# Causal mask of the second score pass moved from TensorE to GpSimd, with a new order of steps on every engine

## The chip, the cores and the metric

The kernel runs on one core of a Trainium2 chip. The metric is the device time of one execution in microseconds, as the median of several runs. The engines are TensorE (PE in the profile, PEld for its weight loads), VectorE (DVE), ScalarE (ACT), GpSimd (POOL) and SyncE (SP), which here only issues transfers.

## The reference

Two gated residual blocks over 64 batches of 128 tokens with 128 channels (x), and a context of 77 tokens with 96 channels:

```python
x = x + tanh(g_xattn) * xattn(layernorm(x), ctx)     # 16 heads of 8, 77 keys, softmax, then a ReLU MLP of 256
x = x + tanh(g_ffn) * ffn(layernorm(x))
# ffn: causal self-attention, 16 heads of 8, then a mixture of experts
h = rms(x) ; q, k = rms(heads(h @ wq.T)), rms(heads(h @ wk.T)) ; v = heads(h @ wv.T)
scores = where(tril, q @ k.T / sqrt(8), -inf) ; attn = softmax(scores)
x = x + (attn @ v) @ wo.T        # channels below 32 left unchanged
out = x + sum over the top 2 of 4 experts of weight * expert(rms(x))
```

## The kernel before

**Groups and stages.** Four batches form a group, so there are 16 groups. A group goes through stage X (attention to the context), stage S (causal self-attention and the gate of the experts) and stage M (the four experts). Each stage is cut into named steps, such as `X.w2`, `S.hT` or `S.s2.1.0` (the last two numbers are the batch of the group and the half of the heads).

**The order.** A table `ORDER` gives each engine one list of steps. Every engine runs its list once per turn t, and a step written `S.hT+2` works in turn t on group t-2. So in the middle of the run each engine repeats its whole list once per group, in order, with several groups in flight; at the start and the end of the run only part of the list is active. The number behind @ is the PSUM bank; steps of the scores and of the wide experts take two banks. A TensorE step waits until the last step in its bank was read out by ScalarE or VectorE.

**Stage S, attention.** The scores are made twice. The first pass, `S.s1` (line 907), has queries as rows; VectorE takes the maximum of each row (`nmaxS`, line 695). The maxima go through `S.nm`, a transpose `S.nmT` (line 914) and a DMA `S.nmD` into the stacked operands. The second pass, `S.s2` (line 923), has keys as rows and the maximum already subtracted; ScalarE writes its exponentials to `prob_s` (line 535), and `S.pv` (line 936) multiplies them by the values. Two batches fit in `prob_s`, so the exponentials of batch b wait until `pv` of batch b-2 has read.

**The mask.** The stacked operands carry the coarse part of the mask, which sets keys of the second half against queries of the first half far below. The remaining triangles of the two 64x64 diagonal blocks are added by `hide`: four TensorE matmuls of 64x256 bf16 (line 887) after each `S.s1` and each `S.s2` step, 8 + 8 steps per group.

**The steps from X to S.** These matter below. `X.w1.0`, `X.w1.1` (line 973) are read by ScalarE (`hx`, line 543). `X.w2` (line 979) needs both. VectorE turns its result into `x` (line 744) and then takes its statistics (`S.ln`, line 610). GpSimd waits for that `x` before it writes `xb` of the next group (line 419), then runs `S.hn`: eight small operations and four of 128x128 (lines 440 to 461). TensorE transposes `hn` (`S.hT`, line 874). After it come `S.qk`, `S.sq`, `S.qkn` (VectorE's rms of q and k), `S.tk`, `S.tq` and the puts of the stacked operands to `S.s1`.

**Other TensorE steps.** Lines 1038, 1044 and 1050 are the wide expert matmuls, 1031 their outputs, 957 and 961 `X.xk` and `X.xv`, 954 `X.xq`, 991 and 997 `S.qk` and `S.v`, 1007 `S.wo`.

Of the kernel before, what the change touches and what calls it, by code (L numbers as in the profile page):

```python
# [61 lines left out]
def columns(parts):
    at, out = 0, {}
    for name, n in parts:
# [8 lines left out]
    "PE": """  # L73
        S.pv.2+4@3 M.e3.out+5@2 X.s2.1.0+2@5 X.s2.1.1+2@3 S.pv.3+4@1 X.pv.0+2@0 X.s2.2.0+2@5 X.s2.2.1+2@3 X.pv.1+2@7
        X.s2.3.0+2@0 M.e0.up+5@5 X.pv.2+2@4 X.s2.3.1+2@0 X.xnT+1@7 S.wo+4@3 X.pv.3+2@4 X.xq+1@2 M.e2.l3+5@0
        S.s1.0.0+3@5 S.s1.0.1+3@3 M.e0.out+5@7 M.e2.out+5@6 M.e1.out+5@2 X.w1.0+2@0 S.s1.1.0+3@6 X.w1.1+2@5
        S.s1.1.1+3@3 S.s1.2.0+3@1 S.xfT+4@0 X.w2+2@5 M.e2.l1+4@6 X.xv+1@1 S.s1.2.1+3@2 X.s1.0.0+1@6 M.e1.w1+4@4
        S.s1.3.0+3@6 S.s1.3.1+3@1 M.e3.down+4@0 S.gate+4@7 X.s1.0.1+1@4 S.v+3@1 X.s1.1.0+1@6 S.hT+2@0 S.nmT+3@3
        X.s1.1.1+1@1 X.s1.2.0+1@6 X.s1.2.1+1@4 S.qk.0+2@0 S.qk.1+2@2 X.s1.3.0+1@0 X.s1.3.1+1@3 M.e2.l2+4@6 X.nmT+1@4
        M.e3.up+4@1 M.e1.w2+4@4 S.s2.0.0+3@6 S.s2.0.1+3@0 S.s2.1.0+3@2 X.xk@6 S.s2.1.1+3@4 S.pv.0+3@7 S.s2.2.0+3@0  # L80
        S.s2.2.1+3@2 S.pv.1+3@5 S.s2.3.0+3@0 X.s2.0.0+1@2 S.tk+2@4 S.tq+2@7 X.s2.0.1+1@0 S.s2.3.1+3@5""",
    "ACT": """
        S.qk.1+2 S.sq+2 M.e2.l2+4 X.nmT+1 M.e3.up+4 S.ge+4 S.s2.0.0+3 S.s2.0.1+3 S.s2.1.0+3 X.hi.k S.s2.1.1+3
        S.s2.2.0+3 S.s2.2.1+3 S.s2.3.0+3 X.s2.0.0+1 S.hi.k+2 X.s2.0.1+1 S.s2.3.1+3 S.hi.q+2 X.s2.1.0+1 X.s2.1.1+1
        X.s2.2.0+1 X.s2.2.1+1 X.s2.3.0+1 X.s2.3.1+1 X.xnT M.e0.up+4 S.ss+3 X.hi.q M.e2.l3+4 X.w1.0+1 X.w1.1+1 S.xfT+3
        M.e2.l1+3 X.xv M.e1.w1+3 M.e3.down+3 S.v+2 S.hT+1 S.nmT+2 S.qk.0+1""",
# [1035 lines left out]
```

## Time and profile before

| what | value |
|---|---|
| median of 3 runs | 1049.65 us (1049.45 to 1052.02) |
| the profiled execution's own time | 1051.16 us |
| its span, first to last instruction | 1049.3 us |
| TensorE matmul busy | 989.8 us, 94% |
| VectorE busy | 729.1 us, 69% |
| ScalarE busy | 600.0 us, 57% |
| GpSimd busy | 332.7 us, 32% |
| matmuls of the mask, line 887 | 1024, 77.8 us busy |

The busy time of matmuls counts each from its start to its modelled end, and neighbours overlap; what a step adds to TensorE is the distance from its start to the start of the next one. Everything else in the table is plain.

### The profile page before, as it was taken

To read this page: it belongs to the slowest core of one execution; us is meant where nothing else is said; L and a number is where in the kernel's file an instruction comes from. 1 tells how busy PE (TensorE), PEld (TensorE's weight loads), DVE (VectorE), ACT (ScalarE), POOL (GpSimd) and SP (SyncE) were. 2 spreads that over 40 slices of the span, in tenths; PEclk is the share of its full clock that TensorE was granted. 3 is DMA by queue.
4 is the path that set the end of the run, shared out by engine and by line. 5 is a ranking of instruction groups with operands and counts; after the bars stand their busy time and mean duration, and the time that the engine had idled before them with its cause. 6 is when DMAs were issued, how large, how long until landed. Compare 5 with 4: busy or idle time off the path is not lost.

```text
span 1049.3 us, 30429 instructions
## 1 busy us (share of the span) xinstructions
PE 989.8 (94%) x12228; PEld 655.0 (62%) x12228; DVE 729.1 (69%) x1749; ACT 600.0 (57%) x835; POOL 332.7 (32%) x621
## 2 busy tenths in 40 slices
...
GB/s 164 31 51 111 19 110 29 111 19 99 38 73 50 46 93 19 110 29 74 50 65 73 24 115 19 94 44 70 53 41 97 20 111 13 63 12 62 12 12 11
DMA packets 68419, 61.33 MB, mean 58 GB/s; under 512 B 13109, under 2 KB 63925, under 8 KB 68149
## 3 DMA queue, kind: packets, MB, share of 16 engines
...
## 4 chain that ended last, share of the span: by engine, by line
PE 85%; DVE 6%; ACT 5%; issue 3%; SPq 1%; DMA 0%; POOL 0%; DVEq 0%; ACTq 0%; POOLq 0%
PE psum L936 13%; PE psum L1031 11%; PE psum L1038 10%; PE psum L1050 10%; PE psum L923 6%; PE psum L907 6%; PE psum L887 5%; PE psum L874 4%; PE psum L973 3%; PE psum L991 3%; PE psum L979 3%; PE psum L1044 2%; PE psum L997 2%; PE psum L954 2%; ACT L589 2%
## 5 line engine op out<-in xcount | busy, mean ns | idle before, releaser
L695 DVE TENSOR_REDUCE nmaxS<-psum 128x8 f32<-128x1024 f32 x128 | 151.8, 1219 | 41.7 <-PE psum L887 41.4
L535 ACT ACTIVATE prob_x<-psum 77x1024 f32<-77x1024 f32 x128 | 125.3, 1017 | 54.1 <-PE psum L923 54.1
L1050 PE MATMUL psum<-xfT,lw 128*128 128x512 f32 x288 | 141.2, 609 | 1.7 <-ACT xfT L586 1.7
L535 ACT ACTIVATE prob_s<-psum 128x1024 f32<-128x1024 f32 x128 | 124.3, 1024 | 4.1 <-PE psum L887 3.9
L695 DVE TENSOR_REDUCE nmaxX<-psum 128x8 f32<-128x616 f32 x128 | 97.1, 794 | 34.0 <-PE psum L907 30.6
L1031 PE MATMUL psum<-lw,act_e 128*128 128x96 f32 x768 | 95.7, 278 | 0.0
L1031 PEld LDWEIGHTS psum<-lw,act_e 128*128 128x128 f32 x768 | 89.7, 192 | 6.1 <-issue 4.2
L856 DVE SCALAR_TENSOR_TENSOR fin<-psum,wts,fin 128x96 f32<-128x96 f32 x256 | 62.9, 309 | 35.4 <-PE psum L1031 33.2
L543 ACT ACTIVATE hx<-psum,b1e 128x512 f32<-128x512 f32 x32 | 22.0, 687 | 108.3 <-PE psum L973 108.3
L1050 PEld LDWEIGHTS psum<-xfT,lw 128*128 128x128 f32 x288 | 49.6, 189 | 45.8 <-issue 38.3
L887 PE MATMUL psum<-cw 64*64 64x256 bf16 x1024 | 77.8, 294 | 0.0
L936 PE MATMUL psum<-prob_x,v_x 77*32 77x128 f32 x2048 | 75.7, 293 | 1.2 <-ACT prob_x L535 1.0
L400 POOL TENSOR_SCALAR x_small<-x_mv 128x4 f32<-128x4 f32 x16 | 3.1, 193 | 227.0 <-DVE x_mv L615 227.0
L470 POOL TENSOR_SCALAR xl<-x,s_small 128x128 f32<-128x128 f32 x64 | 27.6, 445 | 146.9 <-DVE fin L805 146.9
L598 ACT ACTIVATE act_e2a<-psum 128x1024 f32<-128x1024 f32 x32 | 32.8, 1024 | 66.0 <-PE psum L1050 42.4
L936 PE MATMUL psum<-prob_s,v_s 128*32 128x128 f32 x2048 | 69.2, 276 | 0.6 <-ACT prob_s L535 0.6
L936 PEld LDWEIGHTS psum<-prob_x,v_x 77*32 77x32 f32 x2048 | 58.0, 117 | 16.1 <-issue 11.8
L907 PEld LDWEIGHTS psum<-stackTSk,stackTSq 62*128 62x128 bf16 x1024 | 29.1, 95 | 59.8 <-issue 48.9
L598 ACT ACTIVATE act_e<-psum 128x1024 f32<-128x1024 f32 x48 | 49.1, 1023 | 29.1 <-PE psum L1050 18.4
L598 ACT ACT_TABLE_LOAD x49 | 62.9, 1283 | 0.9
L713 DVE STREAM_TRANSPOSE rawX<-psum 128x256 f32<-128x256 f32 x64 | 28.2, 441 | 48.3 <-PE psum L936 48.3
L713 DVE STREAM_TRANSPOSE rawS<-psum 128x256 f32<-128x256 f32 x64 | 28.4, 445 | 47.0 <-PE psum L936 46.9
...
## 6 DMA issues: line engine op xcount, KB each, us to landing
...
```

Of the source, the lines that this page charges most:

```text
L535: sc.activation(prob[stage][0:n, b % 2, u, :], src[0:n, :], ACT.Exp, scale=SCALE).then_inc(taken[stage, step], 1)
L598: sc.activation(to, src, ACT.Silu if step == ("e1", "w1") else ACT.Gelu).then_inc(taken[stage, step], 1)
L695: dve.tensor_reduce(nmax[stage][:, b, :, 4 * u:4 * u + 4], src.rearrange("n (p c) -> n p c", p=2)[:, :, 0:4 * n] .rearrange("n p (i m) -> ...
L713: dve.transpose(raw[stage][:, b].rearrange("n k u c -> n u k c"), src[:, 0:256].rearrange("n (u k c) -> n u k c", u=UNITS, c=32)).then_inc ...
L856: ins = dve.scalar_tensor_tensor(out=fin[:, b, MASKED:DIM], in0=src[:, b * KEPT:(b + 1) * KEPT], scalar=wts[:, b * EXPERTS + e:b * EXPERTS ...
L887: ins = pe.matmul(heads[:, :, HALF * c:HALF * (c + 1)], half16[r:r + HALF, :], c_(name)[r:r + HALF, :], start=False, stop=True, skip_group ...
L907: ins = pe.matmul(dst[:, p * 512 + i * keys:p * 512 + (i + 1) * keys], q[r:r + BOUND, j, b * P:(b + 1) * P], k[r:r + BOUND, j, b * keys:(b ...
L923: ins = pe.matmul(dst[0:keys, p * 512 + i * P:p * 512 + (i + 1) * P], k[r:r + ROWS, j, b * keys:(b + 1) * keys], q[r:r + ROWS, j, b * P:(b ...
L936: ins = pe.matmul(dst[32 * i:32 * i + 32, u * P:(u + 1) * P], v_nat[stage][0:keys, b * PAIRS + 4 * u + i, 32 * p:32 * p + 32], prob[stage] ...
L1031: ins = pe.matmul(dst[:, b * KEPT:(b + 1) * KEPT], act[src][:, c, b * P:(b + 1) * P], l_(name)[:, c * KEPT:(c + 1) * KEPT], start=c == 0, ...
L1038: ins = pe.matmul(dst[:, c * GT:(c + 1) * GT], l_(f"e2_{what}")[:, k * 256 + c * P:k * 256 + (c + 1) * P], act[src][:, k, :], start=k == 0 ...
L1050: ins = pe.matmul(dst[:, c * GT:(c + 1) * GT], w[:, c * P:(c + 1) * P], xfT[:], start=True, stop=True)
```

## The change

`hide` is no longer called after `S.s2`, and its constant `later_row` is gone. In its place each `S.s2` step gets a step `S.mask.b.u` on GpSimd: once ScalarE has written the exponentials, one `affine_select` of 128x1024 float32, in place in `prob_s`, sets those of later keys to zero. `S.pv` waits for the masks of its batch, through the counter `s_pm`, and not for the exponentials themselves. The first pass keeps its mask on TensorE. The lists of all engines are new.

```diff
-CONSTS = [("ident", 128), ("half_ident", HALF), ("later_key", 4 * HALF), ("later_row", 4 * HALF)]
+CONSTS = [("ident", 128), ("half_ident", HALF), ("later_key", 4 * HALF)]
...
     "POOL": """
-        S.lo.k+3 S.lo.q+3 X.lo.k+1 S.xf+4 X.lo.q+1 S.xl+3 X.xb+1 S.hn+2 X.xn""",
+        S.lo.k+3 S.lo.q+3 S.xf+4 X.lo.k+1 X.lo.q+1 S.xl+3 S.mask.0.0+3 X.xb+1 S.mask.0.1+3 S.hn+2 S.mask.1.0+3
+        S.mask.1.1+3 S.mask.2.0+3 S.mask.2.1+3 S.mask.3.0+3 S.mask.3.1+3 X.xn""",
...
+                elif (stage, kind) == ("S", "mask"):
+                    _, b, u = step
+                    pool.wait_ge(taken["S", ("s2", b, u)], now.use("S", ("s2", b, u)))
+                    waits_alone(pool)
+                    pv = prob["S"][:, b % 2, u, :].rearrange("m (i n) -> m i n", i=8)
+                    pool.affine_select(out=pv, in_=pv, compare_op=ALU.is_ge, fill=0.0, base=0,
+                                       pattern=[[0, 8], [1, TOKENS]], channel_multiplier=-1
+                                       ).then_inc(sems["s_pm"], 1)
...
-                                            start=stage == "X" or i == 0, stop=stage == "X", skip_group_check=True)
-                    if stage == "S":
-                        ins = hide(dst, "later_row")
+                                            start=True, stop=True)
...
-                        after(now, (stage, step), ("S", ("v",)), ("S", ("s2", b, 0)), ("S", ("s2", b, 1)))
+                        after(now, (stage, step), ("S", ("v",)))
+                        pe.wait_ge(sems["s_pm"], now.at("s_pm", 2 * b + 2))
```

The lists themselves say little to a reader, so here are two places of the program as each engine sees it. On TensorE, before the change, the last rows between `X.w2` and the transpose of `hn` (`X.w2`, an expert step, `X.xv` and one `S.s1` step stand ahead of them):

```order
L907 MATMUL psum<-stackTXk,stackTXq 128x77 x8
L1050 MATMUL psum<-xfT,lw 128x512 x2
L907 MATMUL psum<-stackTSk,stackTSq 128x128 x8
L887 MATMUL psum<-cw 64x4x64 x4
L907 MATMUL psum<-stackTSk,stackTSq 128x128 x8
L887 MATMUL psum<-cw 64x4x64 x4
L1050 MATMUL psum<-xfT,lw 128x512
L1016 MATMUL psum<-lw,xfT 128x4 x4
L907 MATMUL psum<-stackTXk,stackTXq 128x77 x8
L997 MATMUL psum<-lw,hT 128x128 x4
L907 MATMUL psum<-stackTXk,stackTXq 128x77 x8
L874 MATMUL psum<-ew,hn 128x128 x4
```

And after the change, everything from `X.w2` (line 987 there) to the same transpose (line 883 there; 932 is the second pass, 916 the first, 944 `pv`, 1058 an expert):

```order
L987 MATMUL psum<-ew,hx 128x128 x8
L932 MATMUL psum<-stackTSq,stackTSk 128x128 x8
L969 MATMUL psum<-ew,yT 77x128 x4
L932 MATMUL psum<-stackTSq,stackTSk 128x128 x16
L1058 MATMUL psum<-xfT,lw 128x512 x2
L916 MATMUL psum<-stackTXk,stackTXq 128x77 x16
L944 MATMUL psum<-prob_s,v_s 32x128 x16
L916 MATMUL psum<-stackTXk,stackTXq 128x77 x8
L932 MATMUL psum<-stackTSq,stackTSk 128x128 x8
L916 MATMUL psum<-stackTXk,stackTXq 128x77 x32
L883 MATMUL psum<-ew,hn 128x128 x4
```

Three expert and gate steps, `S.v` and three masked first-pass steps have left this stretch; four second-pass steps, one `pv` and four more first-pass steps of stage X (8 matmuls each) have come in.

On GpSimd, before the change, the same place, from `xb` to `hn`:

```order
L419 TENSOR_TENSOR xb<-x_in,b2g 128x512
L440 TENSOR_SCALAR s_small<-s_mv 128x4
L442 TENSOR_SCALAR s_small<-s_mv 128x4
L444 TENSOR_TENSOR s_small<-s_small,half 128x4
L446 TENSOR_TENSOR s_small<-s_small 128x4
L448 TENSOR_TENSOR s_small<-s_small,s_mv 128x4
L450 TENSOR_SCALAR s_small<-s_small 128x4
L452 TENSOR_TENSOR s_small<-s_small,half 128x4
L454 TENSOR_TENSOR s_small<-s_small 128x4
L461 TENSOR_SCALAR hn<-x,s_small 128x128 x4
```

And after it, to the masks behind `hn`:

```order
L420 TENSOR_TENSOR xb<-x_in,b2g 128x512
L478 AFFINE_SELECT prob_s<-prob_s 128x1024
L441 TENSOR_SCALAR s_small<-s_mv 128x4
L443 TENSOR_SCALAR s_small<-s_mv 128x4
L445 TENSOR_TENSOR s_small<-s_small,half 128x4
L447 TENSOR_TENSOR s_small<-s_small 128x4
L449 TENSOR_TENSOR s_small<-s_small,s_mv 128x4
L451 TENSOR_SCALAR s_small<-s_small 128x4
L453 TENSOR_TENSOR s_small<-s_small,half 128x4
L455 TENSOR_TENSOR s_small<-s_small 128x4
L462 TENSOR_SCALAR hn<-x,s_small 128x128 x4
L478 AFFINE_SELECT prob_s<-prob_s 128x1024 x6
```

One mask has come between `xb` and the small operations of `hn`, another stands ahead of `xb`, and six follow `hn` in a row.

## Rows read from the trace of the kernel before

**Rows 1.** The page, busy us (share of the span) and instructions of each engine

```profile
PE 989.8 (94%) x12228; PEld 655.0 (62%) x12228; DVE 729.1 (69%) x1749; ACT 600.0 (57%) x835; POOL 332.7 (32%) x621
```

**Rows 2.** Stretches: length, busy us (instructions) PE, PEld, DVE, ACT, POOL; clock, DMA, GB/s

```profile
208.46:870.03 661.57, 659.74 (x8406) 438.14 (x8406) 499.05 (x1200) 408.56 (x572) 219.47 (x418) 1.00 0.22 61
...
60.00:120.00 60.00, 43.22 (x478) 29.36 (x478) 38.00 (x76) 19.56 (x27) 22.71 (x45) 0.66 0.22 60
```

**Rows 3.** The chain that ended last, pieces on `X.w2`: start us, us, what

```profile
148.31 1.78 PE psum L979 x16
...
208.46 1.78 PE psum L979 x16
...
870.03 1.78 PE psum L979 x16
...
929.15 1.78 PE psum L979 x16
```

**Rows 4.** TensorE's timeline, second pass: start us, us, engine, line, out<-in [idle <-releaser]

```profile
471.54 0.40 PE L923 MATMUL psum<-stackTSq,stackTSk 64*128 64x128 bf16 x8
471.87 0.30 PE L887 MATMUL psum<-cw 64*64 64x256 bf16 x4
472.10 0.40 PE L923 MATMUL psum<-stackTSq,stackTSk 64*128 64x128 bf16 x8
```

**Rows 5.** Timeline of all engines, first group, `X.w2` to `S.hT`

```profile
56.13 2.05 PE L979 MATMUL psum<-ew,hx 128*128 128x128 f32 x16 [0.78 <-ACT hx L543]
...
58.22 0.75 DVE L744 SCALAR_TENSOR_TENSOR x<-psum,tg,xb 128x512 f32<-128x512 f32 x1 [5.70 <-PE psum L979]
...
59.11 1.26 POOL L419 TENSOR_TENSOR xb<-x_in,b2g 128x512 f32<-128x512 f32 x1 [4.69 <-DVE x L744]
...
66.31 1.09 PE L874 MATMUL psum<-ew,hn 128*128 128x128 f32 x4 [4.56 <-issue]
```

**Rows 6.** TensorE's timeline, a middle turn, `X.w2` and `S.hT`

```profile
448.87 1.95 PE L979 MATMUL psum<-ew,hx 128*128 128x128 f32 x16
...
460.61 0.66 PE L874 MATMUL psum<-ew,hn 128*128 128x128 f32 x4
```

**Rows 7.** Groups by form on GpSimd: count, busy us, mean ns, idle before

```profile
L470 POOL TENSOR_SCALAR xl<-x,s_small 128x128 f32<-128x128 f32 x64 | 27.6, 445 | 146.9 <-DVE fin L805 146.9
...
L486 POOL TENSOR_SCALAR xf<-xl,r_small 128x128 f32<-128x128 f32 x64 | 22.5, 370 | 3.8 <-POOL r_small L479 3.3 <-PE psum L1038 0.5
...
L427 POOL CAST midSq<-leftSq 128x512 bf16<-128x512 f32 x16 | 9.8, 610 | 0.0
...
L440 POOL TENSOR_SCALAR s_small<-s_mv 128x4 f32<-128x4 f32 x16 | 3.1, 193 | 0.7 <-DVE s_mv L615 0.5
```

**Rows 8.** Timeline of all engines at `X.w1.1` and the second half of `hx`

```profile
506.33 1.13 PE L973 MATMUL psum<-attTX,ew 128*128 128x512 f32 x2
...
507.49 0.69 ACT L543 ACTIVATE hx<-psum,b1e 128x512 f32<-128x512 f32 x1 [0.93 <-PE psum L973]
```

**Rows 9.** Groups by form: first-pass maxima of stage S, ScalarE's table loads

```profile
L695 DVE TENSOR_REDUCE nmaxS<-psum 128x8 f32<-128x1024 f32 x128 | 151.8, 1219 | 41.7 <-PE psum L887 41.4
...
L598 ACT ACT_TABLE_LOAD x49 | 62.9, 1283 | 0.9
```

**Rows 10.** Timeline of all engines, second turn of the fill, `X.nmT` to the puts

```profile
74.49 0.22 PE L914 MATMUL psum<-cw,nmax_partsX 128*128 128x128 bf16 x1 [2.10 <-DVE nmax_partsX L708]
...
78.89 0.65 PE L923 MATMUL psum<-stackTXq,stackTXk 64*77 64x128 bf16 x8 [3.52 <-DMA stackTXq<-nmaxTX]
...
79.80 2.02 PE L874 MATMUL psum<-ew,nat 128*128 128x128 f32 x8 [0.26 <-DVE nat L790]
...
90.72 0.61 SPq L325 DMA_DIRECT2D stackTSq<-loSq  x1
```

**Rows 11.** Line 724 by tile: duration ns min/median/max, first and last start us, form

```profile
L724 DVE TENSOR_TENSOR attX<-rawX,rsumX x16: 691/691/693, 49.1 to 915.9; 128x512 f32<-128x512 f32 x16
L724 DVE TENSOR_TENSOR attS<-rawS,rsumS x16: 691/878/1290, 135.1 to 1008.0; 128x512 f32<-128x512 f32 x16
```

More of the change, by code:

```diff
@@ L73 @@
     "PE": """
[L74 to L78, printed above, removed]
@@ L79 @@
-        X.s1.1.1+1@1 X.s1.2.0+1@6 X.s1.2.1+1@4 S.qk.0+2@0 S.qk.1+2@2 X.s1.3.0+1@0 X.s1.3.1+1@3 M.e2.l2+4@6 X.nmT+1@4
-        M.e3.up+4@1 M.e1.w2+4@4 S.s2.0.0+3@6 S.s2.0.1+3@0 S.s2.1.0+3@2 X.xk@6 S.s2.1.1+3@4 S.pv.0+3@7 S.s2.2.0+3@0
-        S.s2.2.1+3@2 S.pv.1+3@5 S.s2.3.0+3@0 X.s2.0.0+1@2 S.tk+2@4 S.tq+2@7 X.s2.0.1+1@0 S.s2.3.1+3@5""",
+        S.s2.2.1+4@5 S.s2.3.0+4@3 S.qk.0+3@7 S.qk.1+3@0 S.pv.1+4@2 X.nmT+2@7 S.s2.3.1+4@0 M.e3.up+5@5 M.e2.l3+5@3
+        S.pv.2+4@2 X.xk+1@1 S.pv.3+4@6 S.tk+3@5 S.tq+3@2 X.s2.0.0+2@0 M.e3.out+5@7 S.v+3@4 M.e0.out+5@6 S.wo+4@5
@@ new lines @@
+        M.e1.w2+5@2 M.e2.out+5@0 X.s2.0.1+2@2 X.s2.1.0+2@6 X.s2.1.1+2@4 M.e1.out+5@1 X.xnT+1@0 X.s2.2.0+2@2 X.pv.0+2@7
+        X.pv.1+2@5 S.xfT+4@0 S.s1.0.0+3@1 X.s2.2.1+2@6 S.s1.0.1+3@4 M.e3.down+4@0 S.s1.1.0+3@2 S.s1.1.1+3@6
+        M.e2.l1+4@4 S.s1.2.0+3@0 X.s2.3.0+2@2 S.s1.2.1+3@6 S.s1.3.0+3@4 S.gate+4@1 X.s2.3.1+2@0 S.s1.3.1+3@2 X.xq+1@7
+        X.pv.2+2@4 X.pv.3+2@1 S.nmT+3@6 M.e0.up+4@2 M.e2.l2+4@5 X.w1.0+2@0 X.w1.1+2@7 S.s2.0.0+3@1 X.w2+2@4
+        S.s2.0.1+3@6 X.xv+1@0 S.s2.1.0+3@3 S.s2.1.1+3@0 M.e1.w1+4@6 X.s1.0.0+1@4 X.s1.0.1+1@0 S.pv.0+3@3 X.s1.1.0+1@4
@@ L82 @@
+        S.s2.2.0+3@0 X.s1.1.1+1@6 X.s1.2.0+1@3 X.s1.2.1+1@6 X.s1.3.0+1@3 S.hT+2@0 X.s1.3.1+1@1""",
     "ACT": """
[L83 to L86, printed above, removed]
+        S.nmT+3 S.ge+4 M.e0.up+4 M.e2.l2+4 X.w1.0+2 X.w1.1+2 S.s2.0.0+3 S.s2.0.1+3 X.xv+1 S.s2.1.0+3 S.s2.1.1+3
@@ L87 @@
+        M.e1.w1+4 S.s2.2.0+3 S.hT+2 S.s2.2.1+3 S.qk.0+2 S.qk.1+2 S.sq+2 S.s2.3.0+3 X.nmT+1 S.s2.3.1+3 M.e3.up+4 X.hi.k
+        S.hi.k+2 M.e2.l3+4 S.hi.q+2 S.v+2 X.s2.0.0+1 S.ss+3 X.s2.0.1+1 X.s2.1.0+1 X.s2.1.1+1 X.xnT X.s2.2.0+1 S.xfT+3
+        X.s2.2.1+1 M.e3.down+3 M.e2.l1+3 X.s2.3.0+1 X.s2.3.1+1 X.hi.q""",
     "DVE": """
-        X.w2+2 S.ln+2 X.s1.0.0+1 S.s1.2.1+3 S.s1.3.0+3 S.s1.3.1+3 S.gate+4 S.nm+3 X.s1.0.1+1 X.s1.1.0+1 X.s1.1.1+1
-        X.s1.2.0+1 X.s1.2.1+1 S.g1+4 X.s1.3.0+1 X.s1.3.1+1 X.nm+1 S.qkn+2 M.e1.w2+4 X.ln X.r.k S.pv.0+3 S.pv.1+3
```

14 lines of the change are left out of this document (8 added, 6 removed).

## The prediction, written before the changed kernel was run

> **What bounds the kernel now.** I read the busy shares first, to see that TensorE alone is near its limit at 94%, with GpSimd at 32% [rows 1]. Then I cut the span where the chain that ended last passes `X.w2`, the only step I need as a clock. It starts at 56.13 us for the first group [rows 5], after two more turns at 148.31, then at 208.46, and eleven turns later at 870.03, the last at 929.15 [rows 3]. So the span of 1049.3 splits into 56.1 + 92.2 (two turns) + 60.15 + 661.6 (eleven turns) + 59.1 + 120.15. A middle turn is 661.57 / 11 = 60.14 us, and in those turns TensorE is busy for 659.74 of 661.57 us at a granted clock of 1.00 [rows 2]. There is no wait to remove there: only less work on TensorE, or new waits, move the turn.
>
> **What is removed.** In the second pass a mask call starts at 471.87 and the next step at 472.10, and the eight score matmuls ahead of it take 0.33 [rows 4]. Other calls in that turn give 0.23 or 0.24, so a call adds 0.235 us to TensorE, less than the busy time of its rows because neighbours overlap. Eight calls a group leave: 1.9 us. The turn's start-to-start distances in the timeline sum to 60.04; without the eight calls they sum to 58.2 in any order, give or take 0.2 for steps that change neighbours.
>
> **What is added, and its price.** GpSimd gets eight `affine_select` of 128x1024 a group. The trace has none. The cast of 512 columns against an operation of 4 is (610 - 193) / 508 = 0.82 ns a column [rows 7], which gives 0.19 + 0.84, some 1.05 us: the low end, a pure copy. The `xf` form, one input and two operations, is (370 - 193) / 124 = 1.43 ns a column [rows 7], which gives 0.19 + 1.46 = 1.65 us. The `xl` form, (445 - 193) / 124 = 2.03 ns [rows 7], gives 2.3 us, the high end. I take 1.65, since a select that computes its own predicate has one input and more than one operation. Below nothing is excluded, since no mask stood on GpSimd before. In sum that is 13 us more of GpSimd per turn on top of 219.47 / 11 = 20 [rows 2]: far from its limit as a total. What counts is where they stand.
>
> The Trainium skill (GPSIMD Engine Reference, Elementwise, side-by-side cycle accounting) puts a tight loop without data-dependent branches at 1.8 cycles an element at best, 768 ns for 512; by it a mask would be an estimated 1.54 us, and the sum below would be about 1.5 us lower. No run here shows that yet.
>
> **The wait that I expect: `S.hT`.** In the first group nothing else was in the way, and the chain reads: `X.w2` starts 56.13, `x` on VectorE 58.22, `xb` on GpSimd 59.11, which waited for `x`, and after the small operations and `hn` the transpose starts at 66.31, after TensorE had stood still for 4.56 [rows 5]. That is 10.2 us, and all of it is dependency. In a middle turn of before, TensorE has other work for 460.61 - 448.87 = 11.74 us [rows 6], so nothing is waited for. The new order has less there. Going by the distances in the same timeline, 6.35 us of steps leave this stretch (`M.e2.l1` 1.72, three masked `S.s1` 1.70, `M.e3.down` 0.96, `S.gate` 0.88, `S.v` 1.09) and 3.3 come in (four `S.s2` 1.34, `pv` 1.0, four `X.s1` 0.96): 8.7 us. And the chain gets longer, since one mask now stands between `xb` and the small operations: 10.2 + 1.65 = 11.85. So TensorE waits 3.15 us in each turn. Even with a mask that costs nothing it would wait 1.5. Behind `S.hT` stand `S.qk` and everything else of the turn, up to the next `X.w2`; so the turn closes on itself and the wait is paid every time.
>
> A second constraint at the same place would hold TensorE almost as long without `hn`: seven of the eight `X.s1` steps now follow each other, in banks that VectorE must first read one after the other. Chaining them from the first `X.s1` brings the seventh to 1.7 us behind its unhindered place. It hides under the 3.15.
>
> **Smaller waits.** `X.w2` needs `hx`, which is ready 507.49 + 0.69 - 506.33 = 1.85 us after `X.w1.1` starts [rows 8]. The new order leaves only 0.99 + 0.335 between them: 0.5 us. `X.s2.3.1` wants the bank of `S.gate`, whose copy stands on VectorE behind a 1.2 us maximum: 0.3 us. `pv.1` needs two masks behind `hn`, 3.3 us, and TensorE reaches it 3.4 us after `S.hT` starts: nothing at 1.65, but 1.4 us at 2.3. `pv.2` and `pv.3` stand behind the expert steps of 1.8 and 3.5 us, which hide their masks; at 2.3 `pv.3` waits 0.6. ScalarE's list now changes function eight times a turn against four, 5.1 us more of table loads at 1.283 [rows 9], on an engine that is busy 408.56 / 11 = 37 of 60 us [rows 2]; the one between `M.e1.w1` and `S.s2.2.0` ends just as `hn` does, so I cost it at nothing. If `hn` came earlier, it would be the next to hold `S.hT`.
>
> Middle turn: 58.2 + 3.15 + 0.5 + 0.3 = 62.15 us, 2.0 more than before.
>
> **Start and end.** In the fill few steps are active, and the chain of one group sets the time. In the new order `X.w2` of the next group stands behind all of the first pass, `S.nmT` and the first `S.s2`; before, it stood behind five of eight first-pass steps. For group 0: `tk` at 79.80, and the last put is issued at 90.72 [rows 10] and landed an estimated 3 us later, since `X.nmT` took 4.4 to be copied, sent and used [rows 10], at 93.7; eight maxima at 1.22 [rows 9] and their first 0.6 to 103.8; `S.nm` 0.7; `nmT` to the second pass 78.89 - 74.49 = 4.4 [rows 10], 109.1; `X.w2` at 109.5. That is 53.4. The next turn: 11.85 to `hT`, 10.6 to `tk`, 13.9 to the landed put, 15.4 as above: 51.8. Together 105.2 against 92.2. At the end the new lists leave 94.3 us of TensorE work behind the last `X.w2`, where the old ones had 110.2 for 120.15 us. But the chain of group 15 is longer than that work: 53 to its second pass, 28 to `xfT`, then 25.4 of expert steps in a row and about 5 of copies, last output and store: 111.5.
>
> Sum: 56.1 + 105.2 + 12 x 62.15 + 60 + 111.5 = 1078.6, against 1049.3: 29 us more. Added to the median of 1049.65 it is 1079 (the profiled execution itself took 1051.16). With the mask at 1.05 the turn is 61.55 and the span 1071; at 2.3 the turn is 64.8 and the span 1113.
>
> **Rivals.**
> Faster: TensorE does not wait at `S.hT`. Then the turn is 58.2 + 0.5, and with fill turns of 49 the sum is 56.1 + 98 + 704 + 57 + 111 = 1026. For it speaks that TensorE has no idle time now, so that every removed call counts. It turns on one number, the distance from `X.w2` to `S.hT`: it decides once the chain is under 8.7 us, and the shortest seen is 10.2. Chance 0.13.
>
> About the same: the mask is nearly free and the fill is as long as before. Turn 58.2 + 1.5 + 0.8 = 60.5, sum about 1049.3 + 13 x 0.4 - 9 (the shorter end) = 1046 to 1055. Chance 0.09 within the bound below.
>
> VectorE and GpSimd hold each other up. `attS` and `attX` are the same operation on the same shape; `attX` never meets GpSimd and takes 691 to 693 ns, `attS` does and takes 878, up to 1290 [rows 11]. The chain of `S.qkn` has nine operations with two inputs in SBUF, and in the new order it runs under four or five masks; `S.tk` comes some 1.5 to 2.5 us after it. If each mask holds one operation for its whole length, `nat` is 3 to 4 us late and TensorE waits some 1.5 us at `S.tk`: turn 63.65, sum 1098. The Trainium skill (SBUF — State Buffer, Who interferes with whom) says that a VectorE instruction with two SBUF inputs and a GpSimd instruction that reads SBUF exclude each other for the whole instruction; by that rule the rows on `attS` should show the full overlap, and the extra 0.19 us is only part of it. Chance 0.22.
>
> The clock: the stretch from 60 to 120 us ran at 0.66 [rows 2], with a wait of 4.56 us near its start [rows 5]. A wait of 3 us in every turn could cost the clock for part of each turn; `S.qk` and `pv` there took about twice their time. With 3 us of a turn at half speed the sum is about 1115. Chance 0.06.
>
> The removed calls give nothing back, because weight loads they covered come into view: 1.9 us a turn more, 1103. Chance 0.03.
>
> **How the numbers follow.** The forecast itself, a wait at `S.hT` and a span of 1071 to 1113, has 0.47; with the rivals above it on the slow side, slower has 0.78. A measurement of this kernel can't tell less than about 0.3%, or 3 us, from no change. Faster 0.13, same 0.09, slower 0.78. The predicted time is 1079. The range goes from 1048, the near-free mask, to 1113, which leaves out the faster case and the worst of the slow ones.
>
> **What would show it.** Right: the turn between two `X.w2` at about 62 us; TensorE idle some 3 us before the transpose of `hn`; GpSimd with a mask of 1.1 to 2.3 us between `xb` and the small operations; line 887's successor with 512 matmuls. Wrong: a turn under 60, `S.hT` less than 10 us behind `X.w2`, masks under 1 us, or a wait at `pv` or `tk` in place of the one at `S.hT`. The whole would be wrong if the lists give another step order than I read, or if a step outside this stretch holds the turn.

## The result and the profile after

The changed kernel takes 1135.34 us (median of 4 runs, 1132.84 to 1140.98) against 1050.42 us for the kernel before on the same chip: ratio 1.0814, 95% interval 1.0769 to 1.0859. It is slower, as forecast, but by 85 us and not by 29; the time lies outside the range of 1048 to 1113.

The page of the profile after, the shares of the engines and the group of the masks, to be read against [rows 1, 7]:

```profile
PE 1010.7 (89%) x11716; PEld 674.0 (59%) x11716; DVE 784.5 (69%) x1749; ACT 687.2 (61%) x891; POOL 494.0 (44%) x749
...
L478 POOL TENSOR_SCALAR_AFFINE_SELECT prob_s<-prob_s 128x1024 f32<-128x1024 f32 x128 | 138.3, 1098 | 106.4 <-ACT prob_s L544 104.9
```

TensorE has 512 matmuls fewer and is busy 21 us longer. A mask costs 1.10 us on GpSimd, near the low end of the bounds.

`X.w2` starts at 56.72, 112.08 and 175.04 us, twelve turns later at 949.95 and for the last time at 1015.85 in a span of 1134.8. So the parts are 56.7 + 118.3 (fill) + 12 x 64.58 + 65.9 + 118.95, where the forecast had 56.1 + 105.2 + 12 x 62.15 + 60 + 111.5. A middle turn of the changed kernel on TensorE, from `X.w2` to the transpose of `hn`, against [rows 6]:

```profile
499.62 2.02 PE L987 MATMUL psum<-ew,hx 128*128 128x128 f32 x16 [0.54 <-ACT hx L552]
...
503.68 0.40 PE L932 MATMUL psum<-stackTSq,stackTSk 64*128 64x128 bf16 x8 [0.34 <-ACT v_x L580]
...
507.84 0.40 PE L932 MATMUL psum<-stackTSq,stackTSk 64*128 64x128 bf16 x8 [0.20 <-DVE nmaxX L704]
508.07 0.31 PE L916 MATMUL psum<-stackTXk,stackTXq 62*128 62x77 bf16 x8
508.90 0.31 PE L916 MATMUL psum<-stackTXk,stackTXq 62*128 62x77 bf16 x8 [0.52 <-DVE rawS L722]
509.59 0.31 PE L916 MATMUL psum<-stackTXk,stackTXq 62*128 62x77 bf16 x8 [0.37 <-DVE nmaxX L704]
510.29 0.37 PE L916 MATMUL psum<-stackTXk,stackTXq 62*128 62x77 bf16 x8 [0.39 <-DVE nmaxX L704]
511.24 1.09 PE L883 MATMUL psum<-ew,hn 128*128 128x128 f32 x4 [0.57 <-POOL hn L462]
```

The transpose stands 11.62 us behind `X.w2`; the forecast said 11.85. But there is no single wait of 3.15 at the transpose. Behind `X.w2` there are six, 2.4 us in all, and all but the last are for banks that ScalarE and VectorE have yet to read out. On GpSimd, the chain of the forecast stands nearly as it was drawn, with one mask between `xb` and the small operations. The mask ahead of `xb`, which the forecast costed at nothing, holds `xb` for some 0.4 us: it starts 3.43 us behind `X.w2`, against 3.02 in the kernel without these masks (below). The rows:

```profile
501.98 1.10 POOL L478 TENSOR_SCALAR_AFFINE_SELECT prob_s<-prob_s 128x1024 f32<-128x1024 f32 x1 [1.78 <-ACT prob_s L544]
503.05 1.26 POOL L420 TENSOR_TENSOR xb<-x_in,b2g 128x512 f32<-128x512 f32 x1
504.27 1.09 POOL L478 TENSOR_SCALAR_AFFINE_SELECT prob_s<-prob_s 128x1024 f32<-128x1024 f32 x1
505.34 0.19 POOL L441 TENSOR_SCALAR s_small<-s_mv 128x4 f32<-128x4 f32 x1
...
509.35 1.74 POOL L462 TENSOR_SCALAR hn<-x,s_small 128x128 f32<-128x128 f32 x4 [0.24 <-POOL s_small L455]
```

What the sum did not hold is in the granted clock, the first number behind POOL, in short stretches of the same turn (columns as in [rows 2]):

```profile
504.00:508.00 4.00, 3.80 (x70) 2.17 (x68) 1.72 (x3) 3.95 (x5) 3.51 (x9) 1.00 0.33 97
508.00:510.00 2.00, 1.01 (x32) 0.62 (x28) 2.00 (x4) 1.99 (x2) 1.68 (x4) 1.00 0.03 8
510.00:512.00 2.00, 1.13 (x12) 0.91 (x12) 1.65 (x3) 0.13 (x1) 2.00 (x4) 0.61 0.00 0
512.00:514.00 2.00, 2.00 (x27) 1.53 (x26) 1.23 (x2) 1.52 (x2) 2.00 (x3) 0.50 0.00 0
514.00:516.00 2.00, 2.00 (x6) 1.57 (x5) 1.71 (x10) 0.60 (x2) 1.37 (x2) 0.50 0.00 0
516.00:518.00 2.00, 2.00 (x33) 1.26 (x34) 0.00 (x0) 0.80 (x3) 0.00 (x0) 0.69 0.00 0
518.00:520.00 2.00, 2.00 (x24) 1.01 (x16) 1.39 (x2) 2.00 (x4) 0.00 (x0) 1.00 0.00 0
```

TensorE is about half busy for 4 us, the clock falls to the lower of its two levels, 1.2 GHz, in the second half of them, and it comes back some 6 us later. In that time the transpose takes 1.09 us where it took 0.66 [rows 6]; with `S.qk` and two score steps behind it the loss is some 2.6 us. So this turn reads 58.2 + 3.55 (all waits that the timeline shows in it, those of 0.36 at `X.s2.3.1` and 0.26 at the transposes of `nat` among them) + 2.6 = 64.35; 64.66 was measured. The clock falls at this place in every turn, in some for a shorter time: the mean of the 8 us behind `X.w2` + 10 is 0.57 to 0.58 in eight of thirteen turns and 0.79 in five.

One turn of the twelve is 68.3 us long. There the clock also fell at a second place, behind the wait of 0.36 us for the copy of the gate at 355.99 us:

```profile
304.38:372.70 68.32, 64.71 (x732) 42.51 (x733) 50.19 (x115) 43.49 (x57) 31.08 (x48) 0.90 0.22 60
...
355.00:367.00 12.00, 11.64 (x99) 6.60 (x99) 8.22 (x19) 5.32 (x8) 0.00 (x0) 0.58 0.23 60
```

### The profile page after: what moved, and what is told of

The parts are those of the page before. It is cut to its first block, busy times and chain, and to the rows that moved or that the text cites. A ratio compares the mean times of both kernels' runs of the same rounds, so it can differ in the third digit from the quotient of the medians.

```text
span 1134.8 us, 29828 instructions
## 1 busy us (share of the span) xinstructions
PE 1010.7 (89%) x11716; PEld 674.0 (59%) x11716; DVE 784.5 (69%) x1749; ACT 687.2 (61%) x891; POOL 494.0 (44%) x749
## 4 chain that ended last, share of the span: by engine, by line
PE 59%; DVE 15%; POOL 9%; ACT 8%; issue 8%; SPq 1%; DMA 0%; POOLq 0%; DVEq 0%; ACTq 0%
PE psum L1039 10%; PE psum L1058 10%; PE psum L944 6%; PE psum L1046 6%; PE psum L999 5%; PE psum L932 4%; PE psum L883 4%; DVE nmaxS L704 3%; PE psum L916 3%; PE psum L981 3%; PE psum L896 2%; POOL prob_s L478 2%; ACT prob_s L544 2%; PE psum L962 2%; ACT L544 2%
## 5 line engine op out<-in xcount | busy, mean ns | idle before, releaser
L478 POOL TENSOR_SCALAR_AFFINE_SELECT prob_s<-prob_s 128x1024 f32<-128x1024 f32 x128 | 138.3, 1098 | 106.4 <-ACT prob_s L544 104.9
L1058 PE MATMUL psum<-xfT,lw 128*128 128x512 f32 x288 | 148.5, 635 | 2.1 <-ACT act_e2b L607 1.1
L428 POOL CAST midXq<-leftXq 128x512 bf16<-128x512 f32 x16 | 9.7, 609 | 313.7 <-DVE leftXq L691 313.7
L544 ACT ACTIVATE prob_s<-psum 128x1024 f32<-128x1024 f32 x128 | 128.4, 1022 | 9.3 <-PE psum L932 7.7
L704 DVE TENSOR_REDUCE nmaxX<-psum 128x8 f32<-128x616 f32 x128 | 94.2, 788 | 56.1 <-PE psum L916 56.0
L722 DVE STREAM_TRANSPOSE rawS<-psum 128x256 f32<-128x256 f32 x64 | 28.1, 439 | 62.4 <-PE psum L944 62.4
L944 PEld LDWEIGHTS psum<-prob_s,v_s 128*32 128x32 f32 x2048 | 53.7, 112 | 28.7 <-issue 27.2
L944 PE MATMUL psum<-prob_x,v_x 77*32 77x128 f32 x2048 | 69.4, 293 | 0.8 <-ACT prob_x L544 0.8
L916 PE MATMUL psum<-stackTXk,stackTXq 62*128 62x77 bf16 x1024 | 40.8, 211 | 31.0 <-DVE nmaxX L704 15.4
L932 PE MATMUL psum<-stackTSq,stackTSk 64*128 64x128 bf16 x1024 | 53.7, 237 | 11.4 <-ACT v_x L580 4.8
L916 PEld LDWEIGHTS psum<-stackTXk,stackTXq 62*128 62x128 bf16 x1024 | 25.9, 102 | 56.0 <-issue 22.9
```

Source lines behind the costliest of these rows:

```text
L478: pool.affine_select(out=pv, in_=pv, compare_op=ALU.is_ge, fill=0.0, base=0, pattern=[[0, 8], [1, TOKENS]], channel_multiplier=-1).then_in ...
L544: sc.activation(prob[stage][0:n, b % 2, u, :], src[0:n, :], ACT.Exp, scale=SCALE).then_inc(taken[stage, step], 1)
L704: dve.tensor_reduce(nmax[stage][:, b, :, 4 * u:4 * u + 4], src.rearrange("n (p c) -> n p c", p=2)[:, :, 0:4 * n] .rearrange("n p (i m) -> ...
L722: dve.transpose(raw[stage][:, b].rearrange("n k u c -> n u k c"), src[:, 0:256].rearrange("n (u k c) -> n u k c", u=UNITS, c=32)).then_inc ...
L916: ins = pe.matmul(dst[:, p * 512 + i * keys:p * 512 + (i + 1) * keys], q[r:r + BOUND, j, b * P:(b + 1) * P], k[r:r + BOUND, j, b * keys:(b ...
L944: ins = pe.matmul(dst[32 * i:32 * i + 32, u * P:(u + 1) * P], v_nat[stage][0:keys, b * PAIRS + 4 * u + i, 32 * p:32 * p + 32], prob[stage] ...
```

## The experiments

Theory A, formed on these rows: the new order leaves TensorE too little work between `X.w2` and the transpose; the waits there cost 3 us in each turn, and the clock that they bring down costs as much again. Rival B: the masks on GpSimd set the turn, by their own time and by what they block on VectorE. All ratios are to the kernel before, run beside.

| run | median us | ratio (95%) | mean of 12 turns |
|---|---|---|---|
| changed kernel | 1135.34 | 1.0814 (1.0769 to 1.0859) | 64.58 |
| new lists, mask on TensorE | 1120.59 | 1.0619 (1.0583 to 1.0655) | 63.68 |
| new lists, no second mask | 1113.01 | 1.0555 (1.0533 to 1.0577) | 63.15 |
| new lists, xb behind hn | 1116.38 | 1.0611 (1.0574 to 1.0648) | 63.15 |
| new lists, work in the waits | 1118.03 | 1.0596 (1.0572 to 1.0621) | 63.18 |
| the same, at the gate too | 1110.52 | 1.0538 (1.0503 to 1.0574) | 62.34 |
| the same, xb behind hn | 1106.73 | 1.0516 (1.0494 to 1.0538) | 62.39 |
| old lists, masks on GpSimd | 1099.29 | 1.0420 (1.0398 to 1.0443) | 62.78 |
| old lists, no second mask | 1046.56 | 0.9947 (0.9932 to 0.9963) | 59.87 |
| old lists, two masks moved | 1048.39 | 0.9961 (0.9947 to 0.9976) | 59.89 |
| three masks moved | 1059.01 | 1.0058 (1.0038 to 1.0078) | 60.37 |
| three others | 1068.39 | 1.0147 (1.0124 to 1.0171) | 60.80 |
| three, TensorE's order kept | 1062.39 | 1.0098 (1.0077 to 1.0120) | 60.36 |

### The order without the masks on GpSimd

```diff
+                    if stage == "S":
+                        ins = hide(dst, "later_row")
...
-        S.lo.k+3 S.lo.q+3 S.xf+4 X.lo.k+1 X.lo.q+1 S.xl+3 S.mask.0.0+3 X.xb+1 S.mask.0.1+3 S.hn+2 S.mask.1.0+3
-        S.mask.1.1+3 S.mask.2.0+3 S.mask.2.1+3 S.mask.3.0+3 S.mask.3.1+3 X.xn""",
+        S.lo.k+3 S.lo.q+3 S.xf+4 X.lo.k+1 X.lo.q+1 S.xl+3 X.xb+1 S.hn+2 X.xn""",
```

> The new order, but with the second pass masked on TensorE again and no masks on GpSimd. Theory A (the order leaves too little between X.w2 and the transpose of hn, and the waits there also cost the granted clock): the waits stay, the eight mask calls come back at 0.235 us (1.9 a turn) and lengthen the stretch to the transpose by 0.9 us, so the turn stays at 64 to 66 us and the whole at 1130 to 1150. Rival B (the masks on GpSimd and what they block on VectorE set the turn): the extra wait goes with the masks, turn about 61, whole 1065 to 1085.

The turn is 63.68 and the whole 1121: nearly A, 0.3 and 9 us below its ranges, and far from B. With all the work on the engines where it was before, the new order alone costs 67 us. In seven of its thirteen turns the clock stays at 1.00 at the transpose, and the mean turn is 0.9 us shorter than the changed kernel's in spite of 1.9 us more of work.

> The changed kernel with the mask of the second pass left out altogether (this leaves out part of the computation: the exponentials of later keys inside the two 64-blocks stay in). No mask on either engine. Theory A: the chain to hn is 1.1 us shorter, the wait through the X.s1 banks on VectorE stays; turn 62.5 to 64, whole 1105 to 1130. Rival B: all of the loss was the masks; turn 58 to 59, whole below 1050.

It is the kernel just above without the two lines on `hide`: no engine applies the mask within the 64-blocks of the second pass. A again: 63.15, and 1113. The masks on GpSimd cost 1.43 us a turn. With them VectorE is busy 784.5 us, without them 750.0, so they do hold it up. Of that little reaches TensorE in the middle turns: a wait of some 0.26 us for a bank that VectorE reads, at the transposes of `nat`, in eight of the twelve, where the kernel without masks has none.

By the ratios, the new order makes the kernel 6.2% slower, the eight removed calls give back 0.6, and the masks on GpSimd add 2.6.

### The clock

```diff
+            WARM = {("X", ("s1", 1, 1)), ("X", ("s1", 2, 0)), ("X", ("s1", 2, 1)), ("X", ("s1", 3, 0)), ("S", ("hT",))}
...
+                if own in WARM:
...
+                        pe.wait_ge(taken["S", ("s2", 0, 0)], USE[("S", ("s2", 0, 0)), g])
+                        for _ in range(2):
+                            pe.matmul(psum[:, 2 * BANK_F32:2 * BANK_F32 + C_N], ident16, cw[:], start=True, stop=True)
```

> The changed kernel with two extra matmuls of 448 columns into a spare bank ahead of each of the steps where TensorE waits between X.w2 and the transpose of hn (X.s1.1.1, 1.2.0, 1.2.1, 1.3.0, S.hT), ten in all in each turn, about 1.9 us of work. Theory A with the clock as its second half (the waits drop the granted clock to 0.5 for some 6 us behind the transpose, 2.6 us a turn): the work falls into the waits, the clock stays at 1.00 behind the transpose, turn 61.5 to 63, whole 1090 to 1115. Rival (the clock falls for another reason, or costs nothing): the same time as the changed kernel or up to 25 us more.

More work in each turn makes the kernel 17 us faster by the medians, and 23 by the ratios. Eight of the twelve turns take 62.3 us, the others 64.0 to 67.3, and for these the two numbers lie just above the ranges of the theory. The next run adds to it:

```diff
+                if own == ("X", ("s2", 3, 1)) and active("PE", ("S", ("gate",)), now.g + LATE_BY["PE", own]):
+                    for _ in range(2):
+                        pe.matmul(psum[:, 0:C_N], ident16, cw[:], start=True, stop=True)
```

> As the run before with extra matmuls in the waits, and two more of them ahead of X.s2.3.1, where TensorE waits 0.36 us for the bank that the copy of the gate empties. With the extra matmuls ahead of the transpose alone, nine of the turns took 62.3 us and the others 64.0 to 67.3. Theory (the wait of 0.36 us is a second place at which the granted clock can fall, in some turns and not in others): all turns take 62.3 to 62.5, whole 1103 to 1110. Rival (the longer turns have another cause): five turns stay at 64 or more, whole 1116 to 1122.

Eleven of the twelve turns take 62.3 us, one 62.6, and the median is 1110.5, at the upper end of the range. (In the run before it was eight turns of 62.3, and not nine as the expectation says.) One turn, whole, with the clock at 1.00:

```profile
492.84:555.17 62.33, 60.81 (x745) 39.77 (x745) 50.02 (x110) 43.40 (x57) 30.40 (x47) 1.00 0.22 59
```

The extra matmuls only add work, so what they give can only be the clock: 64.58 - 62.34 = 2.2 us a turn at least.

### What holds the transpose

```diff
-        S.lo.k+3 S.lo.q+3 S.xf+4 X.lo.k+1 X.lo.q+1 S.xl+3 S.mask.0.0+3 X.xb+1 S.mask.0.1+3 S.hn+2 S.mask.1.0+3
+        S.lo.k+3 S.lo.q+3 S.xf+4 X.lo.k+1 X.lo.q+1 S.xl+3 S.mask.0.0+3 S.mask.0.1+3 S.hn+2 X.xb+1 S.mask.1.0+3
```

> The changed kernel with one difference in GpSimd's list: both masks that stood around xb now run ahead of hn together and xb runs behind hn, so that hn no longer waits for xb (1.2 us). Theory A1 (what holds TensorE back between X.w2 and the transpose of hn are the reads of the X.s1 banks by VectorE, the chain to hn is only just as long): hn is earlier, the transpose moves by 0 to 0.6 us, turn 64.0 to 64.6, whole 1125 to 1135. Theory A2, the one of the prediction (the chain to hn alone sets the place): each turn is 1.1 to 1.2 us shorter, and the clock comes back in part; turn 62.5 to 63.4, whole 1105 to 1120.

Neither is quite right. The place of the transpose moves by 0.70 us, from 11.62 to 10.92, a little more than A1 gave, and TensorE waits for `hn` no more:

```profile
500.35 0.31 PE L916 MATMUL psum<-stackTXk,stackTXq 62*128 62x77 bf16 x8 [0.52 <-DVE rawS L722]
501.03 0.31 PE L916 MATMUL psum<-stackTXk,stackTXq 62*128 62x77 bf16 x8 [0.37 <-DVE nmaxX L704]
501.74 0.32 PE L916 MATMUL psum<-stackTXk,stackTXq 62*128 62x77 bf16 x8 [0.39 <-DVE nmaxX L704]
501.98 0.74 PE L883 MATMUL psum<-ew,hn 128*128 128x128 f32 x4
```

But the mean turn is 1.43 us shorter, as A2 said; the other 0.73 is what the clock gave back, less new waits that are shown below. Both numbers, 10.92 and 63.15, are those of the kernel without any second mask. For the place of the transpose this says that GpSimd's chain no longer holds it. That the means are equal is in part chance, since the clock fell in other turns and to another extent in the two. Here is one turn of each in which it stayed at 1.00, first without masks, then with them and `xb` behind `hn`:

```profile
240.37:301.32 60.95, 58.20 (x732) 39.08 (x733) 46.11 (x105) 43.41 (x57) 19.72 (x37) 1.00 0.20 57
```

```profile
236.33:297.77 61.44, 58.42 (x732) 39.07 (x733) 49.65 (x110) 43.41 (x57) 30.42 (x47) 1.00 0.21 59
```

So the masks still cost 0.49 us where they do not hold the transpose of `hn`, 0.26 of it in the wait at `nat`. In five of the twelve turns of this kernel TensorE waits 0.91 at `X.nmT` in place of that. It is for VectorE, whose cast ahead of it took up to 3.13 us under the masks (the second line is this kernel, the third the one without masks):

```profile
314.10 0.22 PE L923 MATMUL psum<-cw,nmax_partsX 128*128 128x128 bf16 x1 [0.91 <-DVE nmax_partsX L717]
...
L715 DVE CAST nmax_partsX<-nmaxX 128x64 bf16<-128x64 f32 x16 | 33.9, 2116 | 0.6
...
L714 DVE CAST nmax_partsX<-nmaxX 128x64 bf16<-128x64 f32 x16 | 3.4, 215 | 0.6
```

The larger part of what the masks cost in the changed kernel is the chain to `hn`, 0.70 us a turn before the clock is counted. Most of the rest comes through VectorE.

The next run has this edit and both of those with extra matmuls:

> The changed kernel with both repairs: extra matmuls in the waits (twelve in a turn, 2.3 us of work) and xb behind hn. Theory: the clock stays up and the transpose is no longer held by hn, but the extra matmuls and the X.s1 banks still take their time; against 62.34 with the extra matmuls alone the transpose is 0.3 to 0.9 us earlier; turn 61.5 to 62.0, whole 1098 to 1106, all turns alike. Rival (the gain of xb behind hn was in the clock alone): turn 62.3, whole 1108 to 1112.

For the turn the rival holds: 62.39 us, and the transpose at 11.87, as without this edit. With work in the waits, the banks of `X.s1` and the extra matmuls set its place. The whole, 1106.73, lies between the two ranges. What it is faster by than the run without this edit, 4 us, is not in the twelve turns but ahead of them: in the profiled executions, 7 us apart, the first `X.w2` starts 4.4 us earlier and the two turns of the fill take 3.7 less.

### The old order, and what a removed mask call is worth

> The order of before on TensorE, ScalarE, VectorE and SyncE, with the eight masks on GpSimd placed behind the small steps of hn (one mask of 1.10 us each). Theory A: nothing stands in the chain to the transpose of hn, its 11.7 us stay covered; but pv.0 and pv.1 now follow their masks closely, one or two waits of up to 1.5 us each. Turn 58.5 to 61, whole 1025 to 1060. Rival B (masks on GpSimd slow VectorE by up to 55 us in all and this decides): turn 63 or more, whole above 1095.

The lists of the other engines are those of before; GpSimd's is:

```diff
-        S.lo.k+3 S.lo.q+3 X.lo.k+1 S.xf+4 X.lo.q+1 S.xl+3 X.xb+1 S.hn+2 X.xn""",
+        S.mask.3.1+4 S.lo.k+3 S.lo.q+3 X.lo.k+1 S.xf+4 X.lo.q+1 S.xl+3 X.xb+1 S.hn+2 S.mask.0.0+3 S.mask.0.1+3
+        S.mask.1.0+3 S.mask.1.1+3 S.mask.2.0+3 S.mask.2.1+3 X.xn S.mask.3.0+3""",
```

The turn is 62.78 and the whole 1099. A missed both. Of B the whole is in its range and the turn 0.2 us below, and it named the right cause, the masks on GpSimd; but they do not act through VectorE, which is busy 746 us against 729 and for which no middle turn waits. In seven of the twelve turns the clock stays at 1.00 and they take 62.4. The waits of over 0.1 us in one of these:

```profile
241.63 0.79 PE L965 MATMUL psum<-yT,ew 96*128 96x308 f32 x2 [1.06 <-ACT prob_s L544]
...
244.04 1.08 PE L944 MATMUL psum<-prob_s,v_s 128*32 128x128 f32 x32 [1.26 <-POOL prob_s L478]
...
246.13 1.08 PE L944 MATMUL psum<-prob_s,v_s 128*32 128x128 f32 x32 [0.46 <-POOL prob_s L478]
...
254.60 1.08 PE L944 MATMUL psum<-prob_s,v_s 128*32 128x128 f32 x32 [1.33 <-POOL prob_s L478]
```

Three of the four, 3.05 us, are of `pv` for its masks: with the steps of TensorE where they were, a mask comes too late behind its exponentials. In the other five turns the clock falls behind these waits (0.83 from 491 to 497 us and 0.77 to 500 in one of them), and they take 63.1 to 63.7. The wait of 1.06 is not for a mask: it is for ScalarE's exponentials. To see it by itself:

```diff
-                    if stage == "S":
-                        ins = hide(dst, "later_row")
```

> The kernel before with the mask calls of the second pass left out and nothing put in their place (this leaves out part of the computation: the mask inside the two 64-blocks of the second pass). Theory of the prediction: each call adds 0.235 us to TensorE, turn 60.14 - 1.88 = 58.26, whole 1022 to 1027. Rival E (the calls also covered the times of ScalarE, which writes the exponentials, and of the banks; without them TensorE waits): turn 59 to 59.6, with waits at X.xk and pv, whole 1032 to 1042.

Rival E, and more than it said: the whole takes 1046.56. All eight calls are gone, nothing is put in their place (the mask within the 64-blocks is missing), and a turn is 0.27 us shorter, not 1.9. One turn, and the waits in it:

```profile
505.47:565.34 59.87, 57.94 (x735) 38.93 (x734) 45.53 (x110) 37.00 (x52) 19.94 (x38) 1.00 0.22 61
```

```profile
528.14 0.84 PE L923 MATMUL psum<-stackTSq,stackTSk 64*128 64x128 bf16 x24
530.05 0.79 PE L955 MATMUL psum<-yT,ew 96*128 96x308 f32 x2 [1.06 <-ACT prob_s L535]
...
533.20 1.08 PE L934 MATMUL psum<-prob_s,v_s 128*32 128x128 f32 x32 [0.43 <-ACT prob_s L535]
...
535.02 0.42 PE L923 MATMUL psum<-stackTXq,stackTXk 64*77 64x128 bf16 x8 [0.42 <-ACT prob_s L535]
```

TensorE's own work did shrink, to 57.94 us. The waits took it back: 1.06 + 0.43 + 0.42 = 1.91. ScalarE shows why, in one row of its timeline in the kernel before and one in this one:

```profile
475.50 2.90 ACT L535 ACTIVATE prob_s<-psum 128x1024 f32<-128x1024 f32 x3
```

```profile
532.10 3.79 ACT L535 ACTIVATE prob_s<-psum 128x1024 f32<-128x1024 f32 x4
```

It writes an exponential every 0.9 to 1.0 us without a gap. In the kernel before it was as full as TensorE in this stretch already, though over the whole it stood at 57% [rows 1]:

```profile
470.00:480.00 10.00, 9.85 (x176) 5.95 (x176) 7.83 (x25) 9.77 (x12) 3.13 (x7) 1.00 0.03 6
```

### Masks moved one by one

If a call is worth something only where ScalarE isn't waited for, a few masks may still pay. A kernel was made in which each second-pass mask is on the engine whose list names it:

```diff
-        S.lo.k+3 S.lo.q+3 X.lo.k+1 S.xf+4 X.lo.q+1 S.xl+3 X.xb+1 S.hn+2 X.xn""",
+        S.mask.3.1+4 S.lo.k+3 S.lo.q+3 X.lo.k+1 S.xf+4 X.lo.q+1 S.xl+3 X.xb+1 S.hn+2 S.mask.2.0+3 X.xn""",
```

> The lists of before, unchanged but for two of the eight masks of the second pass, those of S.s2.2.0 and S.s2.3.1, which stand on GpSimd in the place of two mask calls of TensorE (pv of their batches is reached late enough that GpSimd has finished). Theory A (a removed mask call is worth 0.235 us where its place on GpSimd makes nothing wait): turn 60.14 - 0.47 = 59.7, whole 1043 to 1046. Rival D (every mask on GpSimd costs TensorE something, by what it blocks on VectorE or by cover taken from other waits): no faster than before, 1049 to 1060.

It is the fastest of the kernels that compute everything: 1048.39, ratio 0.9961 (0.9947 to 0.9976), 59.89 a turn. That is short of what was expected, and as good a turn as the 59.87 with all eight calls gone. Half of the expected 0.47 is there; the rest went into one wait of 0.18 at `X.s2.0.0`, again for an exponential.

Three more differ from it in their lists; GpSimd's, in the order of the runs:

```diff
+        X.xn+1 S.mask.3.0+4 S.mask.3.1+4 S.lo.k+3 S.lo.q+3 X.lo.k+1 S.xf+4 X.lo.q+1 S.xl+3 S.hn+2 X.xb+1 S.mask.2.0+3""",
```

> Three masks on GpSimd, those of S.s2.2.0, S.s2.3.0 and S.s2.3.1, five on TensorE, in the lists of before with some two dozen neighbours exchanged so that no TensorE step should wait for them. Theory A: 3 x 0.235 = 0.7 us a turn less, of which a wait of about 0.1 is left; turn 59.5, whole 1040 to 1044. Rival D: 1049 or more.

```diff
+        X.xn+1 S.lo.k+3 X.lo.k+1 S.lo.q+3 S.xf+4 X.lo.q+1 S.xl+3 S.hn+2 X.xb+1 S.mask.1.0+3 S.mask.2.0+3 S.mask.3.1+3""",
```

> Three other masks on GpSimd, those of S.s2.1.0, S.s2.2.0 and S.s2.3.1, again with a few dozen neighbours of before's lists exchanged. Theory A: turn 59.5, whole 1040 to 1046 (the fill some 2 us longer). Rival D, or a small wait that costs the granted clock: 1049 or more, with the clock below 1.00 in middle turns.

```diff
+        X.xb+2 S.mask.0.0+4 S.mask.2.0+4 S.mask.3.1+4 X.xn+1 S.lo.k+3 S.lo.q+3 S.xf+4 X.lo.k+1 X.lo.q+1 S.xl+3 S.hn+2""",
```

> Three masks on GpSimd, those of S.s2.0.0, S.s2.2.0 and S.s2.3.1, with TensorE's steps in the order of before (only some PSUM banks differ) and neighbours exchanged in the lists of ScalarE, VectorE, GpSimd and SyncE. Two masks gave a turn of 59.89 with one wait of 0.18. Theory: if TensorE's steps keep their order they keep their distances, so 0.235 more goes and the wait too; turn 59.45 to 59.7, whole 1040 to 1047. Rival: a new small wait takes it back, turn 59.9 or more, 1048 to 1055.

All three missed; they are slower than the kernel before. One middle turn of each, in this order:

```profile
513.10:573.40 60.30, 59.62 (x754) 39.38 (x753) 45.55 (x110) 36.98 (x52) 23.65 (x41) 1.00 0.22 61
```

```profile
521.90:582.70 60.80, 60.36 (x757) 39.55 (x753) 45.41 (x110) 37.22 (x52) 23.59 (x41) 1.00 0.22 60
```

```profile
514.00:574.30 60.30, 59.13 (x754) 39.51 (x753) 46.27 (x110) 37.24 (x52) 24.19 (x41) 1.00 0.22 61
```

Three calls less should leave 59.98 - 0.71 = 59.27 us of TensorE's work a turn. The last run, in which TensorE kept its order, has 59.13, and loses it to waits of 0.48, 0.38 and 0.18, the first for VectorE and the others for ScalarE's exponentials. The other two, in which neighbours on TensorE changed places, have 59.62 and 60.36: the same steps take up to 1.1 us longer in another order, at a clock of 1.00. Which neighbours cost it stays open.

## Why the prediction was wrong

The direction and the first place were right; the size was not. Of the 56.2 us between the forecast span of 1078.6 and the 1134.8 measured, 29.1 lie in the twelve turns, 13.1 in the fill, 5.9 in the last full turn, 7.5 in the tail and 0.6 ahead of the first `X.w2`.

**The step that failed** is "Middle turn: 58.2 + 3.15 + 0.5 + 0.3 = 62.15 us". As a sum of work and waits it holds (work of 58.20 in the row without masks, waits of 3.55 and not 3.95, and the kernel whose clock was kept up has 62.34 with its extra work), though by terms that offset each other (below). But it prices every microsecond at the clock of 1.00 that the kernel before had [rows 2], while it puts a wait of 3 us into every turn. The lower clock took 2.2 to 2.6 us of each turn. It stood as a rival, at 0.06 and as something apart from the forecast, where it could follow from the forecast itself: a sum with such a wait in it needs a term for the clock. The stretch of [rows 2] with 0.66, behind the wait of [rows 5], gave reason for one. That the waits would bring the clock down for certain it did not show, and other runs here have waits that do not.

**What is removed.** TensorE's work without the calls, 57.94 in the lists of before, is what the forecast took (58.2). That they are worth 1.9 us was wrong in the order of before, where 1.6 of it was hidden under ScalarE. In the new lists the mean turn shows 0.53 of it (63.68 to 63.15). The rival that removed calls give nothing had the right outcome and the wrong cause. And "in any order, give or take 0.2" is refuted by the run with 60.36.

**What is added.** 1.10 us a mask and not 1.65. The section of the Trainium skill that the prediction took its 1.8 cycles from (GPSIMD Engine Reference, Elementwise, side-by-side cycle accounting) also gives 1.03 cycles an element for loop bodies of at most two operations; with the 0.19 us of a small operation [rows 7] that is an estimated 1.07 us. The trace agrees with that, at 1.098; that the select is such a body no run shows.

**The second constraint** was called hidden "under the 3.15": VectorE's reads of the `X.s1` banks did the larger part of the waiting, and `hn` only the last 0.57. With a cheaper mask the two were almost level, which is why taking the mask or `xb` from the chain moved the transpose by 0.70 only. That its place of 11.62 came so near the 11.85 is in part luck: a mask is 0.55 cheaper than costed, and the mask ahead of `xb`, costed at nothing, put back some 0.4.

**The smaller waits.** `hx` is 0.54 (forecast 0.5), the bank of the gate 0.36 (0.3); `pv` waits for no mask in the middle turns, as said. A wait of 0.34 for `v_x`, and those of 0.20 and 0.26, were not seen.

**The fill and the end.** In the second turn of the fill the transpose of `nat` starts 14.4 us behind that of `hn`, where 10.6 were taken, and from `S.nmT` to `X.w2` it takes 8.0 us where 4.8 were taken; the clock is 0.72 in the first of these turns and 0.81 in the second. Without masks the 14.4 are 11.2, so there the masks cost 3.2 us. In the kernel without masks the two turns are nevertheless 58.7 and 59.5, against 55.4 and 63.0: the sum is the same, so for the fill as a whole it is the order that costs. Why the first turn is shorter with the masks stays open. The tail, 118.95, is as long in all kernels with the new lists (117.5 to 119.3), masks or none; its chain was put 7.5 us too short.

**VectorE and GpSimd.** They do hold each other up. From the kernel without masks to the changed one, the same operation of `S.qkn`, one input in SBUF:

```profile
L776 DVE TENSOR_SCALAR qk_small<-qk_small 128x128 int32<-128x128 int32 x16 | 4.3, 270 | 0.5
```

```profile
L777 DVE TENSOR_SCALAR qk_small<-qk_small 128x128 int32<-128x128 int32 x16 | 15.8, 989 | 0.6
```

But in the middle turns `S.tk` waits some 0.26 us at most, and for a bank, not for `nat`, where the rival of 1098 had 1.5. Its victim is in the second turn of the fill, where the wait for `nat` is 2.10 without masks:

```profile
137.93 0.68 PE L883 MATMUL psum<-ew,nat 128*128 128x128 f32 x4 [3.05 <-DVE nat L799]
```

`attS` doubles to 1.39 us in both kernels, so that is not the masks' doing. The prediction named operations with two inputs alone; the Trainium skill (SBUF — State Buffer, Who interferes with whom) says that `tensor_scalar` and casts can take the shared port too, and the traces agree: 0.27 to 0.99 for this one, 0.21 to 2.12 for the cast above.
